# Both norms' inverse roots in one pass on GpSimd, and the second low part of the landed probabilities moved to it, with new instruction orders

### What is the reference?

```python
Q, K, V = xpos(X @ W_Q), xpos(X @ W_K, downscale=True), X @ W_V
p = softmax(Q @ K.T) * 0.9 ** abs(n - m)
x = layernorm(X + p @ V)                       # "first norm", x1
h = silu(fp4(x) @ fp4(w_gate).T) * (fp4(x) @ fp4(w_up).T)     # 704 wide
out = layernorm(x + fp4(h) @ fp4(w_down).T)    # "second norm"
```

### What does the change do?

The scalars of both norms lie in two columns of shared buffers. One call of `norm_variance`, `norm_inverse` and `norm_shift` serves the first norm of tile `i` and the second norm of tile `i-3`. The copy of the second landed half into PSUM and VectorE's subtraction are gone, and GpSimd takes this low part from the landing buffer. The orders of all engines and DMA issues are changed in every step position and in the closing part; step position 1 is shown for GpSimd, VectorE and ScalarE, and the first position for TensorE.

```diff
+R2_BEHIND = 3
-        nm1 = sb("nm1", [P, 1])   # and sq1, ve1, rs1, nb1, nm2, sq2, ve2, rs2, nb2
+        nm = sb("nm", [P, 2])     # and sq, ve, rs, nb
-        mhalf = sb("mhalf", [P, 1])
+        mhalf = sb("mhalf", [P, 2])
...
-            def landed_copied(i):
-                if crosses(i):
-                    act.wait_ge(landed[1], 16 * QUADS * crossing(i))
-                    wait(act, ptl_done[1], i)
-                    wait(act, htl_done, 2 * (i - 3) + 2)
-                    nc.scalar.copy(keys_by_quad(ps_t[:, 1]), landed_half(1)).then_inc(copied, 1)
...
             def h_magnitude(i):
-                    if crosses(i + 2):
-                        wait(act, ptl_done[1], i + 3)
+                    if i == 0:
+                        act.wait_ge(ptl_done[1], FIRST_CROSSING)
...
             def output(i):
                     wait(act, sq2_done, i + 1)
-                    wait(act, nb2_done, i + 1)
+                    wait(act, nb_done, i + 1 + R2_BEHIND)
...
             # VectorE
-            def landed_low(i):
-                if crosses(i):
-                    dve.wait_ge(copied, crossing(i))
-                    dve.wait_ge(pth_done[1], i + 1)
-                    wait(dve, o_done, i)
-                    keys = half_of_keys(1)
-                    tt(pt_l[:, keys, :], ps_t[:, 1], pt_h[:, keys, :].bitcast(F32), ALU.subtract)\
-                        .then_inc(ptl_done[1], 1)
...
             # GpSimd; r1_variance, r1_inverse, r1_shift and the same for r2 are gone
+            def norm_columns(i):
+                return slice(0 if live(i) and i < LAST_TILE else 1, 2 if live(i - R2_BEHIND) else 1)
+
+            def norm_variance(i):
+                if i >= 0:
+                    at = norm_columns(i)
+                    if at.start == 0:
+                        wait(pool, sq1_done, i + 1)
+                    if at.stop == 2:
+                        wait(pool, sq2_done, i - R2_BEHIND + 1)
+                    wait(pool, rs_done, i)
+                    nc.gpsimd.tensor_scalar(ve[:, at], sq[:, at], 1.0 / D, EPS, ALU.mult, ALU.add).then_inc(ve_done, 1)
+
+            def norm_inverse(i):
+                if i >= 0:
+                    at = norm_columns(i)
+                    wait(pool, ve_done, i + 1)
+                    wait(pool, x1_done, min(i, LAST_TILE))
+                    wait(pool, y2_done, i - R2_BEHIND)
+                    tt(rs[:, at], ve[:, at], mhalf[:, at], ALU.pow).then_inc(rs_done, 1)
+
+            def norm_shift(i):
+                if i >= 0:
+                    at = norm_columns(i)
+                    wait(pool, rs_done, i + 1)
+                    tt(nb[:, at], nm[:, at], rs[:, at], ALU.mult).then_inc(nb_done, 1)
+
-            def landed_low(i):
+            def landed_low(i, g):
                 if crosses(i):
-                    pool.wait_ge(pth_done[0], i + 1)
-                    wait(pool, o_first_done, i)
-                    keys = half_of_keys(0)
-                    tt(keys_by_quad(pt_l[:, keys, :]), landed_half(0), keys_by_quad(pt_h[:, keys, :]).bitcast(F32),
-                       ALU.subtract).then_inc(ptl_done[0], 1)
+                    pool.wait_ge(pth_done[g], i + 1)
+                    wait(pool, (o_first_done, o_done)[g], i)
+                    keys = half_of_keys(g)
+                    tt(keys_by_quad(pt_l[:, keys, :]), landed_half(g), keys_by_quad(pt_h[:, keys, :]).bitcast(F32),
+                       ALU.subtract).then_inc(ptl_done[g], 1)
...
             # TensorE, order of positions 0 and 1 (and, with others, 3)
                     scores(now, 0)
                     down(five)
                     values_product_first(two)
+                    scores(now, 1)
+                    x1_transposes(three)
                     values_product_second(two)
-                    x1_transposes(three)
-                    scores(now, 1)
...
             # GpSimd, order of position 1
                     rotate(*turned, 1)
                     x_units(three)
+                    landed_low(two, 1)
                     h_units(four)
                     x_quantised(three)
                     new_x_low(c_x)
-                    r2_variance(five)
                     h_quantised(four, 0)
                     h_quantised(four, 1)
-                    r1_variance(two)
-                    r1_inverse(two)
-                    r2_inverse(five)
-                    r1_shift(two)
-                    r2_shift(five)
+                    rotated_low(*turned)
+                    norm_variance(two)
+                    norm_inverse(two)
+                    norm_shift(two)
                     decay_half(now, 0)
                     decay_half(now, 1)
-                    rotated_low(*turned)
-                    landed_low(one)
+                    landed_low(one, 0)
...
             # VectorE, order of position 1
-                    h_max(four)
                     x_scales(three)
-                    h_scales(four)
                     x_reciprocals(three)
-                    h_reciprocals(four)
-                    row_inverse(two)
+                    h_max(four)
+                    h_scales(four)
                     second_residual(five)
-                    landed_low(two)
+                    h_reciprocals(four)
+                    row_inverse(two)
                     x_shift(three)
                     x_grid(three)
                     turn(one, 0)
...
             # ScalarE, order of position 1
                     output(six)
-                    landed_copied(two)
                     landed_high(two, 1)
                     new_x_high(c_x)
                     x_magnitude(three)
                     h_magnitude(four)
                     x1_high(three)
                     r2_mean(five)
-                    r2_squares(five)
                     rotated_high(*turned)
-                    r1_mean(two)
+                    r2_squares(five)
                     tanh(three, 0)
-                    r1_squares(two)
+                    r1_mean(two)
                     exponential(now)
-                    tanh(three, 1)
+                    r1_squares(two)
                     h_high(four, 0)
                     h_high(four, 1)
+                    tanh(three, 1)
...
```

More of the change, by code:

```diff
@@ L552, in step @@
                     park(one, 0)
+                    store(six)
+                    land(one, 0)
+                    load_x(s)
+                    park(one, 1)
+                    load_residual(one)
+                    land(one, 1)
+                elif j == 1:
+                    park(one, 0)
+                    load_rope(s)
+                    land(one, 0)
+                    store(six)
+                    park(one, 1)
+                    load_residual(one)
+                    land(one, 1)
+                elif j == 2:
+                    park(one, 0)
+                    land(one, 0)
+                    park(one, 1)
+                    load_x(s)
+                    load_residual(one)
+                    store(six)
+                    land(one, 1)
+                elif j == 3:
+                    park(one, 0)
+                    land(one, 0)
+                    store(six)
+                    park(one, 1)
+                    load_residual(one)
+                    land(one, 1)
+                elif j == 4:
+                    park(one, 0)
+                    load_x(s)
+                    store(six)
                     land(one, 0)
@@ L1009, in step @@
                     scores(now, 0)
+                    values_product_first(two)
                     down(five)
+                    projection()
+                    scores(now, 1)
+                    x1_transposes(three)
+                    values_product_second(two)
+                    projected()
+                    gate_up(three, 0)
+                    h_transposes(four, 0)
+                    h_transposes(four, 1)
+                    gate_up(three, 1)
+                    gate_up(three, 2)
+                elif j == 4:
+                    down(five)
+                    scores(now, 0)
+                    projection()
                     values_product_first(two)
-                    projection()
                     values_product_second(two)
@@ L1455, in step @@
                     h_high(four, 0)
+                    h_high(four, 1)
                     tanh(three, 1)
+                    landed_high(one, 0)
+                    tanh(three, 2)
+                    first_norm(two)
+                elif j == 0:
+                    landed_high(two, 1)
+                    output(six)
+                    x_magnitude(three)
+                    h_magnitude(four)
+                    r2_mean(five)
+                    x1_high(three)
+                    landed_high(one, 0)
+                    r2_squares(five)
+                    r1_mean(two)
+                    r1_squares(two)
+                    tanh(three, 0)
+                    exponential(now)
```

(172 more changed lines are left out.)

709 lines of the change are left out of this document (200 added, 509 removed).

### What does the profiler show before the change?

One profiled execution on the slowest core, in us unless ns is written; L12 is line 12 of the kernel. 1 busy time (PEld: TensorE's weight loads), 2 busy tenths in 40 slices (PEclk: granted clock), 3 DMA queues, 4 the chain that ended last, 5 costly groups with the idle time before them and its releaser, 6 DMA issues.

```text
span 985.5 us, 20524 instructions
## 1 busy us (share of the span) xinstructions
PE 960.3 (97%) x6002; PEld 868.2 (88%) x6002; DVE 862.8 (88%) x1995; ACT 649.6 (66%) x1576; POOL 830.5 (84%) x1034
## 2 busy tenths in 40 slices
PE   8999999999999999999999999999999999999996
PEld 7788898989998899998989889898898989889986
DVE  6979888988988988888998888898898888889986
ACT  3655766676666677666676666667666666767754
POOL 5988888898888889889888888889888888887754
PEclk9999999999999999999999999999999999999999
DMA  9124235243442425314352423523334342323300
GB/s 317 44 86 128 88 97 172 91 129 93 130 144 80 137 85 176 109 55 151 104 180 82 130 91 102 172 91 113 107 102 147 106 134 81 99 98 105 115 18 28
DMA packets 116112, 111.27 MB, mean 113 GB/s; under 512 B 12576, under 2 KB 93728, under 8 KB 114080
## 3 DMA queue, kind: packets, MB, share of 16 engines
q1 hardware_dynamic: 115312, 108.91, 34.8%
q10 hardware_dynamic: 688, 1.05, 0.3%
HBM read 69.53 MB, written 40.37 MB: 112 GB/s over the span
## 4 chain that ended last, share of the span: by engine, by line
PE 68%; DVE 12%; POOL 6%; issue 4%; DMA 4%; ACT 3%; SPq 2%; DVEq 0%; POOLq 0%; ACTq 0%
PE ps_g L641 10%; PE ps_g L642 9%; PE ps_g L643 9%; PE ps_oy L641 7%; PE ps_oy L643 7%; PE ps_oy L642 7%; PE ps_s L641 4%; PE ps_s L642 4%; PE ps_s L643 4%; PE ps_t L650 3%; DMA landing<-parking 3%; POOL q_l L2508 2%; POOL h L2485 2%; PE ps_oy L650 1%; DVE turned L1876 1%
## 5 line engine op out<-in xcount | busy, mean ns | idle before, releaser
L2485 POOL TENSOR_TENSOR h<-h,hsc 128x704 f32<-128x704 f32 x126 | 168.6, 1338 | 50.4 <-DVE h L1850 36.6
L2600 POOL TENSOR_TENSOR prob<-prob,decay_t 128x512 f32<-128x512 f32 x128 | 164.8, 1297 | 1.9 <-ACT prob L1289 1.9
L641 PE MATMUL ps_oy<-v_h,pt_h 128*128 128x256 f32 x512 | 149.3, 292 | 0.5 <-DVE pt_l L1886 0.4
L641 PE MATMUL ps_g<-wgu_h,xqt_h 128*128 128x480 f32 (+1 forms) x380 | 148.7, 391 | 0.6 <-DVE h L1819 0.5
L642 PE MATMUL ps_oy<-v_l,pt_h 128*128 128x256 f32 x512 | 144.7, 283 | 0.0
L643 PE MATMUL ps_oy<-v_h,pt_l 128*128 128x256 f32 x512 | 144.6, 282 | 0.0
L643 PE MATMUL ps_g<-wgu_h,xqt_l 128*128 128x480 f32 (+1 forms) x380 | 142.4, 375 | 0.0
L642 PE MATMUL ps_g<-wgu_l,xqt_h 128*128 128x480 f32 (+1 forms) x380 | 142.1, 374 | 0.0
L641 PE MATMUL ps_s<-k_h,q_h 128*128 128x512 f32 x256 | 102.8, 402 | 0.0
L1801 DVE SCALAR_TENSOR_TENSOR th<-th,ps_g 128x240 f32<-128x240 f32 x183 | 71.6, 394 | 33.9 <-ACT th L1219 31.4
L642 PE MATMUL ps_s<-k_l,q_h 128*128 128x512 f32 x256 | 100.2, 391 | 0.0
(11 more groups left out here) (276 smaller groups left out, 3103.6 us busy)
## 6 DMA issues: line engine op xcount, KB each, us to landing
parking<-turned SPq DMA_DIRECT2D x122, 256.0 KB, 2.0
landing<-parking SPq DMA_DIRECT2D x488, 64.0 KB, 2.0
rope_t<-rope SPq DMA_DIRECT2D x15, 1024.0 KB, 5.8
xres<-x SPq DMA_DIRECT2D x64, 128.0 KB, 2.1
out<-yout SPq DMA_DIRECT2D x63, 128.0 KB, 2.0
xin<-x_t SPq DMA_DIRECT2D x14, 512.0 KB, 4.5
first_rope<-rope SPq DMA_DIRECT2D x2, 512.0 KB, 8.2
decay_t<-decay SPq DMA_DIRECT2D x1, 960.0 KB, 12.2
```

What stands on the lines that cost most here:

```text
L641: pe.matmul(dst, a_h, b_h, start=(start and i == 0), stop=False)
L2485: return tt(blocks(dst), blocks(src), sc[:, which, at:at + n].unsqueeze(2).to_broadcast([P, n, QB]), ALU.mult)
L2600: tt(prob[:, keys], prob[:, keys], decay_t[:, lo:lo + CW], ALU.mult).then_inc(decayed, 1)
```

### How long did it take before?

| | before |
|---|---|
| median of 3 runs | 989.11 us (987.08 to 990.42) |
| profiled execution, its own time | 987.3 us |
| its span | 985.5 us |
| granted TensorE clock, mean | 0.998 |
| TensorE busy | 960.3 us, 97% |
| VectorE busy | 862.8 us, 88% |
| ScalarE busy | 649.6 us, 66% |
| GpSimd busy | 830.5 us, 84% |
| TensorE busy in the windows of 120 us from 60 to 900 us | 118.24, 119.54, 118.77, 119.68, 118.31, 118.63, 116.95 us |
| chain that ended last, by engine | PE 68%, DVE 12%, POOL 6%, DMA 4%, ACT 3% |

### What was expected?

The prediction took TensorE to bound the kernel, with only idle time to win: 989.1 us less 5 us, about half of the known 9.1 us of waits, gives 984 us, with 974 to 995 us as the range.

### Did it help?

Run time stayed within half a per cent, down by 0.37%.

The changed kernel takes 985.06 us (median of 5, 983.96 to 986.00) where the kernel before takes 989.08 us (median of 5, 987.08 to 990.42). The ratio is 0.9963, with a 95% interval of 0.9948 to 0.9977: a gain, and a small one. The two profiled executions lie closer together: 987.3 us before and 986.0 us after, with spans of 985.5 and 984.2 us; the one before is among the fastest of its kernel, the one after is the slowest of its five. (Of the TensorE orders in the diff, the first of the two that the heading names is that of the last sequence's steps, not of position 0; the other is position 1.)

The account below looks back on a forecast made before the run.

Parts of the forecast that it names:

- TensorE bounds the kernel and only its idle time can be won: TensorE, busy 119.68 of 120 us from 420 to 540 us; about 10 us idle between 60 and 900 us can be won.
- About half of the 9.1 us of waits for the quantised x is won: TensorE's waits for GpSimd's scaled rows: 5 us won of 9.1 us, taking 989.1 to 984 us.
- GpSimd gains 0.37 us a tile: GpSimd loses power, shift and variance, 0.93 us, and gains a 1297 ns low part: some 22 us more over 61 tiles.
- Three stops at GpSimd in place of six may help: Norm chain: it makes three stops at GpSimd in place of six, which may help; no size given.
- Neither VectorE's 660 ns nor ScalarE's 584 ns a tile lies on TensorE's path by itself: VectorE and ScalarE give up 660 and 584 ns a tile; neither by itself is on TensorE's path.
- The freed bank: Bank of the transposed tiles: without the landed copy, one tile's transposes and the next's magnitudes are no longer separated; may help, unsized.
- The new orders hold the low part early and cover its arrival: Each step: low part early for the second values product; second scores run ahead of that product, covering its later arrival; unsized.
- The strongest way to slower: GpSimd's added 1297 ns ahead of scaling x and h: 0.4 us exposed in half of 61 tiles, 12 us lost, 1001 us.
- Nothing sure at the end: Last 26 us, 8 us idle: no sure gain, since the last chain goes through VectorE and GpSimd in turns.

### Why was the prediction right, and where it missed?

The main cause of the measured 4.0 us (989.08 to 985.06 us) is the order of step position 5 on GpSimd and ScalarE. In the kernel before, GpSimd took the low part of a landed half of the probabilities there, then the 2.41 us low part of the rotated queries, and only then scaled the x that TensorE needs next. When the landing (the transfer that brings the transposed probabilities back) was late, it stood idle, 1.40 us in one case, with both behind it, and TensorE waited up to 1.62 us once in eight steps. The kernel before with that order alone mended (queries' low part ahead of the landed one, the second norm's shift ahead of both) took 985.86 us against 991.03 us, ratio 0.9951 (0.9935 to 0.9967), with none of the moved work. The whole change has 0.9963 (0.9948 to 0.9977), and in its trace these waits are gone, though its landings are as late. In the six middle sequences of the profiled pair the waits for the quantised x fall by about 3 us and the time by 2.7 us. That the same wait is what the whole change won by is read from its trace and from this run; a run that puts the late order back into the changed kernel was not made. The rest of the change, new orders and moved work, nets to about nothing against that order alone, in large opposite parts.

Point by point:

- TensorE bounds the kernel and only its idle time can be won: right as far as the runs show. It is busy 119.47 of 120 us from 420 to 540 us after, and no variant took less than 983.8 us in any run. But GpSimd is close behind: its share of the chain that ended last is 23% after, and 51% with the norms one column at a time.
- About half of the 9.1 us of waits for the quantised x is won, 5 us in all, 984 us: right in size, with luck. These waits fell to 5.1 us between 60 and 900 us, by 4.0 us, and the medians by 4.0 us. That the two agree so well is chance: the first figure is from the profiled pair, whose times differ by 1.3 us, since the changed kernel had lost 0.9 us by 46 us, with the clock at 0.50 for 6.8 us in place of 3.4 us, and 1.5 us at the end. The changed kernel's runs span 2.0 us (983.96 to 986.00), those of the kernel before 3.3 us in the same comparison, and in later ones from 987.73 to 997.34 us. The slower runs of the kernel before have the lower mean clock: 989.53 to 997.34 us at 0.991 to 0.997, 987.73 to 989.89 us at 0.998. With the second norm's shift left behind both long operations the profile shows how such a clock comes about: behind three waits of over 2.2 us it was 0.50 for 3.4 us. So a late landing can cost twice, by the wait and by the clock behind it, and the changed kernel has a trace without such waits. That this is what makes the slower runs of the kernel before was not measured, as they were not profiled.
- GpSimd gains 0.37 us a tile, 22 us in all: too low, 30.1 us measured. The term that failed is the power. It was taken to cost the same on two columns as on one, 548 ns; it takes 692 ns. With that the sum is 2 x (548 + 191 + 191) - (692 + 198 + 193) = 777 ns saved against 1300 ns added, 0.52 us a tile. With 61 low parts and the norms of 64 tiles that is 79.3 - 49.7 = 29.6 us, near the 30.1 us measured.
- Three stops at GpSimd in place of six may help: right, and much undersold. In the new orders nothing is won without it: with the norms one column at a time the changed kernel took 1019.64 us, ratio 1.0296, some 33 us more. Whether that is the number of stops or the 40.9 us more of GpSimd's work was not taken apart. In the old orders merging alone is worth 2.2 us (988.80 against 991.03 us), where GpSimd reached the late landings sooner and idled before them.
- Neither VectorE's 660 ns nor ScalarE's 584 ns a tile lies on TensorE's path by itself: not so in the new orders. With this low part back on VectorE, from ScalarE's copy, the kernel took 995.09 us, ratio 1.0050, about 8.6 us above the changed one, while GpSimd did 74 us less. TensorE then also waited for VectorE's low part of the quantised x, seven times between 60 and 900 us, 1.2 us by the recorded waits. The freed bank may be part of the 8.6 us; the run does not part the two. In the old orders no run took this work off.
- The new orders hold the low part early and cover its arrival: only with both moves of work. The new orders alone took 1018.11 us, ratio 1.0281. What the prediction did not name is the landing and the queries' low part in position 5, the wait that the order there mended.
- The strongest way to slower, the added 1300 ns exposed in half of the tiles, 1001 us: not so in size, but in kind. The waits became 17 of at most 0.55 us up to 900 us, and in the eighth sequence TensorE waits 0.39 to 0.55 us in each of seven steps, where it had waited 1.31 us once.
- Nothing sure at the end: nothing was won, and in the profiled pair something was lost. From the first exponential of the eighth sequence to the end it is 141.6 us after and 140.1 us before.

So the forecast time came from a fair reading of one number, the total of TensorE's waits, and from luck in the share of it taken as won, and not from knowing what made them. It gave no price to the merging, which is worth some 33 us in the new orders, to VectorE's relief in them, or to the new orders themselves, which lose 28 us alone; that these large terms cancel was not foreseen.

### What carries over to other kernels?

When an engine with one queue idles for a transfer, look at what stands behind the wait, in what the bottleneck waits for next: a long operation that is ready belongs ahead of it, and a short one that others wait for belongs ahead of both. An exchange of two long operations that left a 0.19 us operation behind them cost 11.6 us; with that one moved up as well it won 5.2 us, each against the kernel before in its own comparison. A cut in an engine's work, in an order that waits at the same transfer, can become idle time, and an order made for less work is not good without the cut: orders and work have to be tried together.

### What did the runs show of the hardware that was not expected?

A power on GpSimd over a tile of one element a partition takes 548 ns, over two elements 692 ns, while the product beside it goes from 191 to 198 ns and the scale-and-add from 191 to 193 ns. So the second element costs 144 ns more for the power and 2 to 7 ns more for the other two: the price of this power is not all fixed cost even at so small a size.

The transfers that land the probabilities have a median of 2.0 us from issue to landing on the page, yet the chain shows landings of 3.49, 4.75 and 5.89 us in the same step position, and TensorE's wait there grows nearly one for one: 0.25, 1.49 and 2.44 us (the first two in the kernel before, the third with merging alone). In this position, and in position 1, a 1 MB table load is issued ahead of them. In the trace of the kernel before, between 60 and 900 us, the slowest landing of the first group behind each of the thirteen table loads took 4.0 to 4.9 us. Of the 84 groups of landings issued with neither a table load nor a load of x in the 6 us ahead, two had one over 3 us, of 3.6 us. So the late landings go with these loads; no run took a load away, and why they are later in one sequence than in another stays open. The Trainium skill, page "DMA: Bandwidth & Descriptors", section "Latency and other measured facts", has the latency of device memory at 0.2 us on average and 2 us at high load. An estimate from that page's figures is that a landing can come 1.8 us later under load; the spread of 2.40 us between these three is above it, and no run here parts memory latency from other delays.

After some long waits of TensorE the granted clock fell from 1.00 to 0.50 for 3.4 us: after three of the seven of 2.2 to 2.3 us in the kernel with the shift left behind, after one of three of 2.1 to 2.4 us with merging alone, and after the one of 1.94 us with the second low part back on VectorE. Of the kernel before, whose longest wait between 60 and 900 us is 1.62 us, no such stretch is in the trace there.
